# Attention over eight sequences into a routed layer: the second step written out with the second sequence's chain first, and row loads issued four chunks ahead

## The diff under test

The second step (t = 2), until now an instance of `step`, is written out for TensorE, ScalarE and VectorE in functions `second`. In it the routing of sequence 1 is done in the same step as its attention, where the loop does it in the step after; `step` then leaves out routing of sequence 1 (`first=2`). The statistics of the inputs 3 and 4 stand at the beginning. The six matmuls that were put in at step 2 to keep TensorE busy give way to four ahead of `positions`. In `keep_yt` the row loads are issued 4 chunks ahead where it was 6, and after the copy of yt where it was before.

```diff
@@ -117,12 +117,11 @@
     HELD = 4
     EARLY = 4
     WIDE = 1
-    COLD = (2,)
     FINAL = (0, 7, 5, 6, 1, 2, 3, 4)
     BROAD = 2
     ORDER = [(m, e) for m in range(BROAD) for e in range(E)] + [(m, e) for e in range(E) for m in range(BROAD, NCH)]
     RING = E
-    LEAD = 6
+    LEAD = 4
     BEHIND = 3
     assert D == P and CAP % P == 0 and ET % PAIR == 0 and TC * P == 512
 
@@ -764,17 +763,15 @@
 
             def step(do, t):
                 do(turn_g, 1)
-                do(turn_x1, 2, 1, first=1)
-                do(route, 2, 0, first=1)
+                do(turn_x1, 2, 1, first=2)
+                do(route, 2, 0, first=2)
                 do(make_kv, 1)
-                do(route, 2, 1, first=1)
-                if t in COLD:
-                    keep_clock(6, b_t0)
+                do(route, 2, 1, first=2)
                 do(make_o, 1, 0)
                 do(turn_x, 0, 0)
                 do(make_k, 0, 0)
                 do(make_o, 1, 1)
-                do(positions, 2, first=1)
+                do(positions, 2, first=2)
                 do(turn_x, 0, 1)
                 do(turn_o, 1, 0)
                 do(make_q, 0, 0)
@@ -786,6 +783,32 @@
                 do(make_q, 0, 1)
                 do(make_g, 0, 1)
                 do(turn_x1, 1, 0)
+
+            def second():
+
+                b, c = Seq.fixed(1), Seq.fixed(2)
+                turn_g(b)
+                turn_x(c, 0)
+                make_kv(b)
+                make_o(b, 0)
+                make_k(c, 0)
+                make_o(b, 1)
+                turn_o(b, 0)
+                turn_x(c, 1)
+                make_q(c, 0)
+                make_y(b, 0)
+                turn_o(b, 1)
+                make_k(c, 1)
+                make_y(b, 1)
+                turn_x1(b, 0)
+                make_g(c, 0)
+                turn_x1(b, 1)
+                route(b, 0)
+                route(b, 1)
+                make_q(c, 1)
+                make_g(c, 1)
+                keep_clock(4, b_o1)
+                positions(b)
 
             def closing():
 
@@ -821,7 +844,8 @@
             for k in range(HEAD_WARM[1]):
                 turn(b_o1[:, 0:P], ident[:], ident[:])
             head()
-            run(pe, step, 2, NB - 1, (NB, NB))
+            second()
+            run(pe, step, 3, NB - 1, (NB, NB))
             closing()
 
             def products(out, weights, moving):
@@ -1028,6 +1052,27 @@
                 do(first_norm, 0, 1)
                 w2_hi(t - 2)
 
+            def second():
+
+                b, c, d = (Seq.fixed(n) for n in range(1, 4))
+                exp_k(c, 0)
+                keep_ot(b, 0)
+                keep_xt(c, 1)
+                exp_q(c, 0)
+                keep_ot(b, 1)
+                exp_k(c, 1)
+                keep_x1t(b, 0)
+                keep_x1t(b, 1)
+                rough_root(b)
+                exp_q(c, 1)
+                exp_logits(b)
+                first_norm(d, 0)
+                keep_g(c)
+                keep_gt(c)
+                keep_xt(d, 0)
+                first_norm(d, 1)
+                w2_hi(1)
+
             def closing():
 
                 y, z = Seq.fixed(NB - 2), Seq.fixed(NB - 1)
@@ -1064,7 +1109,8 @@
             nc.scalar.preload_act_table_set("natural_log_exp_and_others")
             act.wait_ge(ones_set, 1)
             head()
-            run(act, step, 3, NB - 1, (NB, NB))
+            second()
+            run(act, step, 4, NB - 1, (NB, NB))
             closing()
 
             def split_rows(c):
@@ -1102,12 +1148,12 @@
 
             def keep_yt(c):
                 v = c % 2
-                if BROAD * E <= c + LEAD < CHUNKS:
-                    load_rows(c + LEAD)
                 keep_own(c)
                 act.wait_ge(e_made, c + 1)
                 wait(act, y_turned, c - 1)
                 nc.scalar.copy(yt[:, v, :], bank[6 + v][:, 0:PAIR * P]).then_inc(yt_ready, 1)
+                if BROAD * E <= c + LEAD < CHUNKS:
+                    load_rows(c + LEAD)
 
             walk(split_rows, relu, keep_yt, lambda c: None)
 
@@ -1461,16 +1507,13 @@
 
             def step(do, t):
                 do(mask_kv, 1)
-                do(choose, 2, first=1)
+                do(choose, 2, first=2)
                 do(normalise_o, 1, 0)
-                do(weigh, 2, first=1)
+                do(weigh, 2, first=2)
                 do(phi_k, 0, 0)
                 do(normalise_o, 1, 1)
-                do(find_places, 2, first=1)
-                if t == 2:
-                    first_stats(3)
-                    first_stats(4)
-                elif t <= 5:
+                do(find_places, 2, first=2)
+                if t <= 5:
                     first_stats(t + 2)
                 do(residual, 1, 0)
                 do(phi_q, 0, 0)
@@ -1480,6 +1523,27 @@
                 do(phi_q, 0, 1)
                 do(newton, 1, first=-AHEAD)
                 w2_lo(t - 2)
+
+            def second():
+
+                b, c = Seq.fixed(1), Seq.fixed(2)
+                first_stats(3)
+                mask_kv(b)
+                first_stats(4)
+                normalise_o(b, 0)
+                normalise_o(b, 1)
+                phi_k(c, 0)
+                residual(b, 0)
+                phi_q(c, 0)
+                residual(b, 1)
+                spread(b)
+                phi_k(c, 1)
+                newton(b)
+                choose(b)
+                phi_q(c, 1)
+                weigh(b)
+                w2_lo(0)
+                find_places(b)
 
             def closing():
 
@@ -1508,7 +1572,8 @@
 
             dve.wait_ge(ones_set, 1)
             head()
-            run(dve, step, 2, NB - 1, (NB, NB))
+            second()
+            run(dve, step, 3, NB - 1, (NB, NB))
             closing()
 
             def split_rows(c):
```

## The program it belongs to

```python
x = x + attn(layernorm(x), w_qkv, w_out)
    # q, k = elu(q) + 1, elu(k) + 1;  kv = sum over tokens of k v
    # out = (q kv) / max(q . sum k, 1e-6);  out @ w_out.T
h = layernorm(x)
weights = softmax(h @ W_router.T + b_router)          # 8 experts
top_vals, top_idx = top_k(weights, 2)
# every expert takes its tokens in order, 1280 at most
hmid = relu(einsum('ceh,ehi->cei', tokens, experts_inter))   # 128 -> 512
out  = einsum('cei,eih->ceh', hmid, experts_out) * weight
x = x + scatter_add(out)
```

## Baseline

| what | value |
|---|---|
| time, median of 3 runs | 346.0 us (345.16 to 346.33) |
| the profiled execution's own time | 346.39 us |
| its span | 344.7 us |
| mean granted TensorE clock | 0.934 |
| TensorE matmuls busy | 284.6 us (83%) |
| VectorE busy | 256.2 us (74%) |
| GpSimd busy | 209.8 us (61%) |
| ScalarE busy | 190.9 us (55%) |

### Profiler output for the unedited kernel

One profiled execution on the slowest core, in us unless ns is written; L12 is line 12 of the kernel. 1 busy time (PEld: TensorE's weight loads), 2 busy tenths in 40 slices (PEclk: granted clock), 3 DMA queues, 4 the chain that ended last, 5 costly groups with the idle time before them and its releaser, 6 DMA issues. The chain is left out here.

```text
span 344.7 us, 7040 instructions
## 1 busy us (share of the span) xinstructions
PE 284.6 (83%) x2139; PEld 255.2 (74%) x2139; DVE 256.2 (74%) x994; ACT 190.9 (55%) x456; POOL 209.8 (61%) x229
## 2 busy tenths in 40 slices
PE   4979797998989989788889999699999999995000
PEld 3758566877878778675559999699999999994000
DVE  7677629999988989889969977477767677676412
ACT  3564353748474656553367777377777777773000
POOL 4000377037777777777777777677777777777400
PEclk9999889899998999999899999899999999999555
DMA  7998899705241232313440221223333266217999
GB/s 190 409 359 227 289 344 297 226 21 156 66 135 51 76 112 55 117 41 111 120 133 19 68 61 45 63 86 108 98 102 103 72 211 229 82 56 288 302 386 318
DMA packets 56165, 53.69 MB, mean 156 GB/s; under 512 B 6254, under 2 KB 50600, under 8 KB 55104
## 3 DMA queue, kind: packets, MB, share of 16 engines
q1 hardware_dynamic: 35648, 34.21, 30.9%
q0 software_dynamic: 8704, 11.07, 10.0%
q10 hardware_dynamic: 11776, 7.96, 8.4%
HBM read 23.31 MB, written 34.12 MB: 167 GB/s over the span
## 5 line engine op out<-in xcount | busy, mean ns | idle before, releaser
L529 POOL DMA_INDIRECT places<-xs,spot x128 | 126.0, 984 | 86.7 <-issue 47.4
L549 POOL DMA_INDIRECT shares<-yo,row_tokens x80 | 79.7, 996 | 26.2 <-issue 18.9
L1527 DVE SCALAR_TENSOR_TENSOR hid_lo<-bank,hid_hi 128x512 fp32r<-128x512 f32 x80 | 55.0, 691 | 18.9 <-ACT hid_hi L1082 17.8
L1082 ACT ACTIVATE hid_hi<-bank 128x512 fp32r<-128x512 f32 x80 | 47.8, 599 | 17.0 <-PE bank L831 12.0
L831 PE MATMUL bank<-rt_hi,w_hi 128*128 128x256 f32 x160 | 48.5, 303 | 1.6 <-DVE rt_lo L1373 1.6
L831 PE MATMUL bank<-hid_hi,w_hi 128*128 128x256 f32 x160 | 48.9, 306 | 0.0
L831 PE MATMUL bank<-hid_hi,w_lo 128*128 128x256 f32 x160 | 45.7, 286 | 0.0
L831 PE MATMUL bank<-hid_lo,w_hi 128*128 128x256 f32 x160 | 45.7, 286 | 0.0
L831 PE MATMUL bank<-rt_hi,w_lo 128*128 128x256 f32 x160 | 45.2, 282 | 0.0
L831 PE MATMUL bank<-rt_lo,w_hi 128*128 128x256 f32 x160 | 45.2, 282 | 0.0
L831 PEld LDWEIGHTS bank<-rt_hi,w_hi 128*128 128x128 f32 x160 | 30.5, 191 | 1.8 <-issue 1.8
(11 more groups left out here) (173 smaller groups left out, 624.1 us busy)
## 6 DMA issues: line engine op xcount, KB each, us to landing
places<-empty SPq DMA_DIRECT2D x8, 765.0 KB, 11.1
xs<-in_L_attn_x_dram SPq DMA_DIRECT2D x8, 512.0 KB, 5.3
shares<-zeros SPq DMA_DIRECT2D x8, 512.0 KB
shares<-xs SPq DMA_DIRECT2D x8, 512.0 KB, 4.4
pair_early<-shares SPq DMA_DIRECT2D x4, 1024.0 KB, 5.0
out_dram<-xs ACTq DMA_DIRECT2D x8, 512.0 KB, 7.4
pair_late<-shares SPq DMA_DIRECT2D x4, 1024.0 KB, 7.2
rows<-places ACTq DMA_DIRECT2D x24, 153.0 KB, 2.3
```

The source lines that it names most:

```text
L529: g.indirect_dma_start(out=places, out_offset=bass.IndirectOffsetOnAxis(ap=spot[:, b.n, k, t:t + 1], axis=0), in_=xs[:, b.n, t, :], in_off ...
L549: g.indirect_dma_start(out=shares, out_offset=bass.IndirectOffsetOnAxis(ap=row_tokens[:, c % KEPT, k:k + 1], axis=0), in_=yo[:, c % KEPT, ...
L1082: f(hid_hl[0][:, v, 2 * h:2 * h + 2, :].rearrange("p i n -> p (i n)"), bank[2 + 2 * v + h][:], ACT.Relu).then_inc(h_hi_ready, 1)
L1527: v.scalar_tensor_tensor(out=lo, in0=bank[2 + 2 * w + h][:], scalar=0.0, in1=hi.bitcast(F32), op0=ALU.max, op1=ALU.subtract).then_inc(h_lo ...
```

## A guess before measuring

The prediction took GpSimd to bound the kernel where the change acts and up to the end. From 346.0 us it subtracted 1.5 (2.2 of room less 0.7), counted nothing for the shorter lead, and gave 344.4 us, range 341.5 to 346.6.

## Measured

New time over old: 1.0161, so slower.

The changed kernel takes 350.25 us (median of 4, 349.33 to 351.38) against 345.58 us for the kernel before in the same comparison (344.18 to 346.33): ratio 1.0161, 95% interval 1.0111 to 1.0211. The profiled execution took 349.33 us, its span is 347.6 us. The two profiled executions are 2.9 us apart (spans 347.6 and 344.7 us), less than the medians, which are 4.7 us apart.

The account below looks back on a forecast made before the run.

Parts of the forecast that it names:

- the shorter lead of the row loads: Row loads, late experts: removes ScalarE's 4.37 us wait for the last send, TensorE earlier by about that; counted as nothing.
- GpSimd bounds the kernel up to the end: Sends and share stores: GpSimd hardly waits, about 1.30 us per transfer from 73.48 to 322.56; moving its first send moves the end.
- the second sequence's places come earlier: Ahead of the second sequence's sends: places written 5 to 6 us earlier, after moving 3.18 us of statistics on VectorE.
- the third token tile of the second sequence's sends then waits for the third sequence's second output product: Second sequence's sends: this wait limits what the earlier places gain to 1.5 us.
- 2.2 us of room: Between the third sequence's second output product (76.05) and the third tile's transfer (78.59), less 0.30 of issue: 2.2 us.
- 0.7 us by which the product would come later: TensorE turns the third sequence's g only after the second's positions, so its second output product ends about 0.7 us later.
- The prediction's rival: Third sequence's chain, put last, loses 3.5 us or more; GpSimd waits past 78.59: about 347.3 us; chance of slower 0.17.

## Afterwards

### Why the prediction was wrong

It forecast 344.4 us, 1.6 us less than the 346.0 us on record for the kernel before; the kernel became 4.7 us slower (350.25 against 345.58 us).

**The main cause is a step that the prediction counted as zero: the shorter lead of the row loads.** It said that a lead of four chunks takes away ScalarE's 4.37 us wait for the last send and that TensorE then runs the experts earlier, and it counted nothing for that at the end, as GpSimd would have a backlog to work off; a cost of the shorter lead was not weighed. The wait did go: the turns of yt on TensorE around it, before at 214.18, 220.35 and 225.23 us, now follow every 3.30 us. But the lead was a reserve. A row load issued four chunks ahead, behind the copy, had some 3 us until its turn: issued at 280.09 us, wanted at 279.88 + 3.30 = 283.18. The median landing of 2.3 us fits, the 6.89 us of a load beside two 1 MB loads of the shared pairs does not. TensorE's timeline in the changed kernel, turns of rows (L863) and of yt (L900):

```profile
279.88 0.38 PE L863 MATMUL bank<-ident,rows 128*128 128x128 f32 x2
281.54 0.38 PE L900 MATMUL bank<-ident,yt 128*128 128x128 f32 x2
287.03 0.69 PE L863 MATMUL bank<-ident,rows 128*128 128x128 f32 x2 [3.68 <-DMA rows<-places]
290.06 0.39 PE L900 MATMUL bank<-ident,yt 128*128 128x128 f32 x2
291.71 0.38 PE L863 MATMUL bank<-ident,rows 128*128 128x128 f32 x2
```

From 281.54 to 290.06 it is 8.52 us instead of 3.30, so TensorE loses 5.2 us: the wait, and then a first group of twelve matmuls at 2.51 us where 1.43 is usual. With the lead put back to six, behind the copy, the ratio was 1.0067 (1.0041 to 1.0092) instead of 1.0161 (1.0111 to 1.0211); with the pair loads held back and the lead left at four it was 1.0071 (1.0031 to 1.0112). So about 0.9% of the 1.6%, some 3 us, hangs on this collision. Behind the copy with six chunks in hand a load of rows also took up to 7.2 us, and TensorE did not wait; nor did ScalarE wait for the last send there, so with the written-out step the shorter lead was not needed for that. From its first turn of yt to its last TensorE took 131.3 us before (184.4 to 315.7), 132.1 in the changed kernel (185.6 to 317.7) and 126.9 with six chunks behind the copy (187.5 to 314.4): the change gave TensorE the 4.4 us that it had lost between 214 and 225 us, and took 5.2 back between 282 and 290.

**That GpSimd bounds the kernel up to the end held only as long as its backlog did.** The prediction took over from the kernel before that GpSimd, once it stores the experts' results, hardly waits for them. In the changed kernel the backlog was used up at about 302 us, and GpSimd then waited for TensorE's results: from its first to its last store 323.34 - 218.47 = 104.87 us, against 102.84 before and 102.26 to 102.59 in the four kernels with the written-out step in which TensorE did not wait for rows. That is how TensorE's loss reaches the stores. Behind the last store the changed kernel took another 24.3 us (323.34 to the end of the span, 347.6) against 22.1 before; the last store itself landed after 7.85 us instead of 5.60. Why that stretch grew was not tested.

**That the second sequence's places come earlier was right, and under-estimated.** 5 to 6 us were forecast; the second sequence's first send came at 65.68 instead of 73.48 us, 7.8 earlier, or 6.8 counted from the first send of all (38.67 and 39.63 us).

**That the third token tile of the second sequence's sends then waits for the third sequence's second output product was right too, but both terms were off.** The prediction counted 2.2 us of room between that product and the tile, less 0.7 us by which the product would come later, and so a gain of 1.5 us. Counted from the first send of all, the product ended 38.25 us after it (76.92 - 38.67) instead of 36.42 (76.05 - 39.63): 1.83 us of delay. The room was 1.76 us and not 2.2, because the tile that waits leaves 0.78 us after the product (77.70 - 76.92) and not 0.30: 78.59 - 76.05 - 0.78 = 1.76. The two cancel: the tile left 39.03 us after the first send, before 38.96, and the gain was nil.

**The delay came from TensorE's clock, which the prediction did not price.** In the new order TensorE turns the third sequence's rows ahead of the second's kv product, and stands still 2.09 us for those rows; later it stands still 2.68 us ahead of the second sequence's positions. The output matmuls that follow each wait (L632; TensorE, changed kernel) show what that costs:

```profile
42.30 1.11 PE L584 MATMUL bank<-ident,xn 128*128 128x128 f32 x4 [2.09 <-ACT xn L919]
...
44.22 2.29 PE L632 MATMUL bank<-kvn,phiqt 128*128 128x144 f32 x8 [0.38 <-DVE kvn L1241]
...
63.10 0.20 PE L693 MATMUL bank<-base_bf,ones_bf 1*128 1x64 bf16 x1 [2.68 <-DVE taken L1339]
...
65.08 2.29 PE L632 MATMUL bank<-kvn,phiqt 128*128 128x144 f32 x8 [0.42 <-DVE kvn L1241]
...
69.89 1.15 PE L632 MATMUL bank<-kvn,phiqt 128*128 128x144 f32 x8
```

Eight of them take 2.29 us or 1.15 us, the lower and the higher of the two clock levels (1.2 and 2.4 GHz). With the written-out step alone, the row loads as before, the kernel took 347.04 us (ratio 1.0054, 1.0015 to 1.0093); with TensorE kept busy by fillers at its two waits it took 344.09 us (0.9988, 0.9947 to 1.0029). In the trace with these fillers the clock was 1.00 from 45 to 80 us, and the third sequence's product ended 36.06 us after the first send instead of 38.25; 0.7 of these 2.2 us lie before its output matmuls start (25.67 and 26.41 us after the first send), 1.5 after. So the traces put the step's loss on the clock, and the times bear them out, though their intervals overlap a little. Even with the clock up the step brings no gain that can be measured. The Trainium skill (TensorE: Matmul & The Clock Gate, section What's actually happening) says that the throttled state is the default and that activity releases it; the traces agree, 2.29 us after the wait against 1.15 us in a busy stretch.

Nor does the trace that the sum was built on show what every execution does. With the old order TensorE's clock fell in the second step in that trace (0.93 from 45 to 65 us), but not in two others with the same order of the steps (the row loads of the change alone, and the kernel before without its six fillers; 1.00 in both), where the third tile left 35.66 and 36.41 us after the first send. In all four traces with the new order and its four fillers it left 39.0 to 40.0 us after. So against these two traces of the old order the new one loses some 2.6 us or more, and against the third it draws.

**The prediction's rival named the right direction, for another reason.** A third sequence 3.5 us late or more was to give 347.3 us; it was 1.8 us late.

What stays open: the parts, timed by themselves (1.0054 for the step, 1.0037 with an interval of 0.9982 to 1.0093 for the loads), add up to less than 1.0161. By the medians they add up to more than the 4.7 us: the step 347.04 - 344.45 = 2.6 us, the loads 347.21 - 344.45 = 2.8 us. The whole change was timed in another comparison than its parts, and so was the step with fillers. A lead of four chunks with the loads ahead of the copy was not run. With the old order of the step, the change's row loads alone vary by 8 us from execution to execution (343.39 to 351.19 us), and how often the collision falls on a needed load was not counted.

### What to carry to other kernels

The lead of a prefetch is sized by its worst landing beside the bulk transfers of the same stretch, not by the median: here 6.9 us beside 2.3. A wait that a longer lead causes earlier on may cost nothing when the engine that sets the end has a backlog. Here the wait was gone with six chunks ahead as well, once the load was issued behind the copy. Before a reorder is priced, look at which instruction of its new program TensorE will stand at: here a wait of 2.09 us was followed by eight matmuls at 2.29 us instead of 1.15. An engine that runs back to back in the trace is the bound only while its backlog lasts.

### What the runs showed of the hardware

In these traces a load issued by ScalarE did not pass bulk loads issued by SyncE. A load of 153 KB took 6.89, 7.65 and 7.2 us when the first of two loads of 1 MB had been issued 2 to 3 us earlier, and 2.2 to 2.3 us when these were held back. The Trainium skill (DMA: Bandwidth & Descriptors, section Issuing engines are not separate DMA queues) says that transfers run on the same 16 DMA engines and interleave whichever engine started them. That they share the engines agrees with the traces, but little interleaving shows: from 281 to 284 us, with the load of 280.09 us under way, the queue of the pair loads (q1) moved 161 packets and that of ScalarE's loads (q10) 2, and the small load landed only about when the bulk was done. The DMA queues of the changed kernel in that stretch (packets, MB, share of 16 engines):

```profile
q1 hardware_dynamic: 161, 1.19, 95.7%
...
q10 hardware_dynamic: 2, 0.00, 0.2%
```

The stretches of the changed kernel (us; length, ScalarE busy (instructions), granted TensorE clock, DMA share, GB/s) show the DMA engines full up to 286 us, and the clock that falls to half with TensorE's wait:

```profile
280.00:282.00 2.00, 1.60 (x4) 1.00 0.91 365
282.00:284.00 2.00, 1.29 (x4) 1.00 1.01 421
284.00:286.00 2.00, 0.00 (x0) 1.00 0.99 396
286.00:288.00 2.00, 0.25 (x1) 0.65 0.53 192
288.00:290.00 2.00, 0.72 (x2) 0.50 0.15 41
290.00:292.00 2.00, 1.27 (x4) 0.99 0.20 66
```
